# Attention stage of a four-layer graph network: order of ScalarE's copies and rows, place of the third mean and third norm

## What was changed

ScalarE's pass: the first query-key copy comes ahead of the next unit's rows, these rows are written in two halves, the second of them between the two rounded relations, and the copy of the first values (`move_v(k, 0)`) comes ahead of the third norm's squares. The third mean (`nmean`) is made by ScalarE. VectorE inverts the third norm behind the second mask, aggregates the second norm's statistics ahead of the hits, and waits for its own sums further down.

```diff
-            def rows_b(k):
+            def rows_b(k, b):
                 act.wait_ge(ln_shift[2], k)
                 stand_alone(act, "act")
-                for i in range(UT):
+                for i in range(b * NT, (b + 1) * NT):
                     ins = act.activation(xn_b[:, i, :], x_all[:, UT * k + i, :], ACT.Identity,
                                          scale=rstd[:, 2, i:i + 1], bias=shift[:, 2, i:i + 1])
-                ins.then_inc(ln_rows[2], 1)
+                if b == UB - 1:
+                    ins.then_inc(ln_rows[2], 1)
+
+            def mean(k):
+                act.wait_ge(x3_added, UB * (k + 1))
+                act.activation(nmean[:], sums[:], ACT.Copy, scale=-1.0 / D).then_inc(ln_moments[3], 1)
...
             def phase_b(k, final=None):      # ScalarE
+                move_qk(k, 0)
                 if nxt:
-                    rows_b(k + 1)
-                move_qk(k, 0)
+                    rows_b(k + 1, 0)
                 move_qk(k, 1)
                 if nxt2:
                     move_q(k + 2)
+                move_v(k, 0)
+                mean(k - 1)
                 spread(3, k - 1)
-                move_v(k, 0)
-                for b in range(UB):
-                    high_relations(k, b)
+                high_relations(k, 0)
+                if nxt:
+                    rows_b(k + 1, 1)
+                high_relations(k, 1)
                 move_v(k, 1)
...
             def add_ffn(k):                  # VectorE
                 for b in range(UB):
                     add_ffn_half(k, b)
-                dve.wait_ge(x2_added, UB * (k + 1))
...
                     ins.then_inc(x3_added, 1)
-                dve.wait_ge(x3_added, UB * (k + 1))
...
-            def finish(k):
-                add_att(k)
-                mean(3, k)
...
             def phase_b(k, final=None):      # VectorE
-                finish(k - 1)
+                add_att(k - 1)
                 low_qk(k, 0)
                 low_qk(k, 1)
...
                 mask_relations(k, 0)
-                scale_and_shift(3, k - 1)
                 low_v(k, 0)
                 mask_relations(k, 1)
+                scale_and_shift(3, k - 1)
                 if more:
                     add_magic(k + AHEAD)
...
                 if nxt2:
+                    dve.wait_ge(x2_added, UB * (k + 3))
                     statistics(2, k + 2)
+                    aggregate(2, k + 2)
                 if after(k, 2):
                     hits(k - 2)
-                if nxt2:
-                    aggregate(2, k + 2)
-                if after(k, 2):
                     first_hits(k - 2)
                 if nxt2:
                     scale_and_shift(2, k + 2)
```

More of the change, by code:

```diff
@@ L695, in _ @@
             move_v(0, 1)
-            rows_b(1)
+            for b in range(UB):
+                rows_b(1, b)
             square_relations(0, True)
@@ L1589, in _ @@
             mask_relations(0, 0)
+            dve.wait_ge(x2_added, UB * 2)
             moments(2, 1)
@@ L1596, in _ @@
             add_ffn(2)
+            dve.wait_ge(x2_added, UB * 3)
             moments(2, 2)
@@ L1651, in _ @@
             add_att(UNITS - 1)
+            dve.wait_ge(x3_added, UB * UNITS)
             moments(3, UNITS - 1, nth=0)
```

## The program it belongs to

```python
def _L0_ffn_ref(x, weight):          # codes: x rounded to 8-bit floats
    x_scale = FP8_MAX / jnp.maximum(x_amax, 1e-12)
    x_fp8 = jnp.clip(x2d * x_scale, -FP8_MAX, FP8_MAX).astype(jnp.float8_e4m3fn)
    ...
def _L1_gnn_ref(neuron_states, adjacency, Wq, Wk, Wv):
    q = jnp.einsum('bnd,ed->bne', neuron_states, Wq)
    k = jnp.einsum('bnd,ed->bne', neuron_states, Wk)
    v = jnp.einsum('bnd,ed->bne', neuron_states, Wv)
    rel = jnp.einsum('bnd,bmd->bnm', q, k)
    rel = adjacency.T[None, :, :] * rel
    rel = rel / jnp.linalg.norm(rel, axis=2, keepdims=True)
    return jnp.einsum('bnm,bmd->bnd', rel, v)

x = x + _L0_gnn_ref(_layernorm(x, axis=-1), adj, L0_gnn_weight, L0_gnn_bias)
x = x + _L0_ffn_ref(_layernorm(x, axis=-1), L0_ffn_weight)
x = x + _L1_gnn_ref(_layernorm(x, axis=-1), adj, L1_gnn_Wq, L1_gnn_Wk, L1_gnn_Wv)
x = x + _L1_ffn_ref(_layernorm(x, axis=-1), L1_ffn_W, L1_ffn_b)
```

## Baseline

| What | Before |
|---|---|
| median of three runs | 474.01 us |
| profiled execution, its own time | 469.94 us |
| its span | 468.1 us |
| TensorE matmul busy (PE) | 418.7 us, 89% |
| VectorE busy (DVE) | 400.1 us, 85% |
| ScalarE busy (ACT) | 319.2 us, 68% |
| GpSimd busy (POOL) | 260.4 us, 56% |
| chain that ended last | PE 35%, DVE 31%, issue 13%, ACT 9%, DMA 5%, POOL 3% |

### One profiled run, no edit

How to read it: one execution, slowest core, us unless ns; L and a number is a source line. 1 busy time by engine, 2 the same in 40 slices (tenths; PEclk the granted TensorE clock), 3 DMA queues, 4 the chain that set the end, 5 groups by cost and what they waited for, 6 DMA issues and landing times.

```text
span 468.1 us, 9599 instructions
## 1 busy us (share of the span) xinstructions
PE 418.7 (89%) x2760; PEld 367.4 (78%) x2760; DVE 400.1 (85%) x1123; ACT 319.2 (68%) x773; POOL 260.4 (56%) x267
## 2 busy tenths in 40 slices
PE   6999999999976989999899898998998989668990
PEld 6887878878865978888889897998898989665540
DVE  3889999999889798899989989899899789895740
ACT  1277878787734377777797888887978887544850
POOL 2433242423201757897799799897997636705205
PEclk9899999999999899999999999999999999969996
DMA  8877000000000000101101110011011111011000
GB/s 256 280 216 232 13 0 0 0 0 0 1 1 0 1 1 3 45 0 45 45 0 45 45 45 18 27 45 45 0 45 45 46 46 36 20 36 48 7 1 12
DMA packets 19493, 20.47 MB, mean 44 GB/s; under 512 B 856, under 2 KB 19344, under 8 KB 19344
## 3 DMA queue, kind: packets, MB, share of 16 engines
q1 hardware_dynamic: 18400, 19.38, 12.6%
q10 hardware_dynamic: 688, 0.66, 0.6%
q0 software_dynamic: 384, 0.19, 0.2%
HBM read 11.74 MB, written 8.49 MB: 43 GB/s over the span
## 4 chain that ended last, share of the span: by engine, by line
PE 35%; DVE 31%; issue 13%; ACT 9%; DMA 5%; POOL 3%; DVEq 2%; SPq 1%; ACTq 0%; POOLq 0%
DVE stats L1172 6%; PE psum L956 6%; DMA x_all<-in_x 5%; PE psum L935 4%; PE psum L969 4%; PE psum L945 4%; DVE amax_u L1295 3%; PE psum L898 3%; DVE x_all L1287 3%; ACT buf_n L634 3%; DVE buf_t L1367 2%; PE psum L816 2%; PE psum L1060 2%; DVE buf_r L1441 2%; DVE xn_t_low L1218 2%
## 5 line engine op out<-in xcount | busy, mean ns | idle before, releaser
L421 POOL TENSOR_TENSOR x_all<-x_all,q_rows 128x1024 f32 (+1 forms) x16 | 37.9, 2371 | 80.9 <-DVE buf_n L1196 43.7
L476 POOL TENSOR_TENSOR rel_low<-buf_r,rel_high 128x256 fp32r<-128x256 f32 x64 | 58.8, 942 | 36.4 <-ACT rel_high L657 36.1
L569 ACT ACTIVATE xn_all<-x_all,shift,rstd (+1 forms) x120 | 62.2, 594 | 1.4 <-DVE shift L1214 1.1
L558 ACT ACTIVATE xn_all<-x_all,nmean (+1 forms) x120 | 59.6, 501 | 1.9 <-DVE nmean L1202 0.5
L1172 DVE BATCH_NORM_STATS2 stats<-x_all 128x6 f32 (+1 forms) x132 | 46.0, 408 | 7.1 <-DMA x_all<-in_x 6.7
L462 POOL TENSOR_TENSOR x_all<-x_all,xn_all (+1 forms) x32 | 42.5, 1349 | 14.3 <-DVE v_high L1710 12.2
L454 POOL TENSOR_TENSOR q_rows<-buf_t,buf_m 128x512 bf16<-128x512 f32 x30 | 39.9, 1350 | 9.5 <-DVE buf_t L1367 9.5
L634 ACT ACTIVATE buf_n<-x_all,shift,rstd 128x256 f32 (+1 forms) x60 | 31.2, 591 | 10.3 <-DVE shift L1211 10.2
L657 ACT CAST rel_high<-buf_r 128x512 fp32r<-128x512 f32 x32 | 19.9, 621 | 26.0 <-DVE buf_r L1441 25.9
L831 PE MATMUL psum<-adj_t,buf_n 128*128 128x256 f32 x128 | 31.3, 400 | 3.7 <-DVE buf_n L1196 3.7
L831 PEld LDWEIGHTS psum<-adj_t,buf_n 128*128 128x128 f32 x128 | 24.9, 199 | 9.7 <-issue 6.3
(11 more groups left out here) (226 smaller groups left out, 1272.8 us busy)
## 6 DMA issues: line engine op xcount, KB each, us to landing
x_all<-in_x SPq DMA_DIRECT2D x16, 512.0 KB, 4.5
out<-x_all SPq DMA_DIRECT2D x16, 512.0 KB, 2.9
mlp_sb<-in_mlp SPq DMA_DIRECT2D x1, 1255.5 KB, 11.9
adj_t<-in_adj_turned ACTq DMA_DIRECT2D x1, 256.0 KB, 4.4
gnn_w_sb<-in_gnn_w ACTq DMA_DIRECT2D x1, 256.0 KB, 6.4
q_t<-in_wv_turned SPq DMA_DIRECT2D x1, 256.0 KB, 8.9
ffn_w_sb<-in_ffn_w SPq DMA_DIRECT2D x1, 256.0 KB, 9.1
buf_r<-in_wq SPq DMA_DIRECT2D x1, 256.0 KB, 7.8
```

Source lines behind the costliest of these rows:

```text
L421: pool.tensor_tensor(unit(x_all, k), unit(x_all, k), bias_bc.unsqueeze(1).to_broadcast([P, UT, D]), ALU.add).then_inc(bias_added, 1)
L476: ins = pool.tensor_tensor(rel_t[1][:, b, m], rel_32[:, b, m], rel_t[0][:, b, m].bitcast(F32), ALU.subtract)
L558: ins = act.activation(xn_all[:, UT * k + i, :], x_all[:, UT * k + i, :], ACT.Square, bias=nmean[:, i:i + 1], accum_out=squares[:, i:i + 1])
L569: ins = act.activation(xn_all[:, UT * k + i, :], x_all[:, UT * k + i, :], ACT.Identity, scale=rstd[:, n, i:i + 1], bias=shift[:, n, i:i + 1])
```

## On the chip

Faster: a run takes 2.6% less time than it did.

The kernel takes 459.85 us (median of four runs, 459.43 to 461.49) against 473.0 us of the kernel before in the same comparison (four runs, 470.8 to 474.63). The ratio is 0.9736, with a 95% interval of 0.9697 to 0.9775: 13 us faster. The profiled execution after took 460.23 us.

The account below looks back on a forecast made before the run. The prediction took TensorE as nearly always busy, idling mostly for ScalarE's late codes: 4.9 us in four waits plus one or two of 1.2 us, about 6.5 us, less some returning, leaving 5.5 us: 468.5 us, range 463.5 to 473.0 us.

Parts of the forecast that it names:

- the one that was forecast: Attention stage: ScalarE writes four rows (2.08 us) and two key copies (1.04 us) before the codes; TensorE idled 1.22 us.
- it took 5.5 us from the median of before: Whole kernel: the net gain left from about 6.5 us of waits after some return as smaller waits, giving 468.5 us.
- That the codes would end before TensorE comes for them, and the wait of 1.2 us go: ScalarE's codes, ending at 321.65 us before, should end near 320.2, ahead of TensorE, which was done at 320.57.
- That a sooner aggregate on VectorE would bring the rows forward by about half a microsecond: VectorE aggregates before the hits, which brings the rows' shift forward by about half a microsecond more.
- That the other two rows and the mean would land in gaps of ScalarE: Rows fit between the rounded relations (idle 0.7 to 0.9 us), ending 326.8 against TensorE's 326.97; mean a small ScalarE operation.
- the estimated 0.2 to 0.3 us: ScalarE: estimated cost of the small operation that makes the mean after it leaves VectorE, 0.2 to 0.3 us.
- the forecast's way to the other side: Second row pair late, TensorE waiting in some 14 units by half of 1.04 us: about 481 us; slower 0.08.
- That four waits after 250 us, and one or two before, make about 6.5 us: TensorE's waits for codes: four between 250 and 410 us, 4.9 us together, plus one or two of 1.2 us earlier.
- That some of it, about 1 us, would come back as smaller waits: Some of the 6.5 us of TensorE's waits was expected back as smaller waits, leaving a 5.5 us gain.

## Afterwards

### Why the prediction was right in its mechanism and wrong in its size

The main cause of the 13 us is the one that was forecast: ScalarE wrote four rows of the next unit and two copies before the codes that TensorE waited for. With ScalarE's order changed alone, the kernel took 463.93 instead of 474.15 us, 10.2 us less, and TensorE's waits for the codes were gone. With everything but that order, it took 479.0 us, 1.1% more than before. A rival lay near: in two traces of the kernel before, VectorE's hits (a comparison that it makes ahead of the next shift) took twice as long in exactly the units that were long. But long hits are not needed for a long unit: with everything but ScalarE's order changed, every unit took over 16.3 us with hits of 0.60 us.

The forecast of 468.5 us (463.5 to 473.0) was right on the direction and the wait, and too timid by 8.7 us. Of these, 4.1 us lie in its base: it took 5.5 us from the median of before (474.01 us), while the waits were counted in a quicker execution (469.94 us). Another 4.2 us lie in the size: between the two profiled executions the change is worth 9.7 us. The last 0.4 us is that the profiled execution after was slower than its median. Step by step:

- That the codes would end before TensorE comes for them, and the wait of 1.2 us go: right on the wait, but not with time to spare. In the trace after TensorE starts 0.13 us behind the end of the codes, the same distance as in the kernel before where it had waited for them. They come just in time.
- That a sooner aggregate on VectorE would bring the rows forward by about half a microsecond: not borne out as a gain. With this move alone the kernel took 474.81 us against 474.15, and TensorE still waited for the codes eleven times, 14.3 us.
- That the other two rows and the mean would land in gaps of ScalarE: right for the whole change, with hardly a margin: TensorE turns the second pair of rows 0.15 to 0.18 us behind its end, and where it had to wait for these rows, it started 0.13 us behind them. The mean took ScalarE 0.21 us, in the estimated 0.2 to 0.3 us. The fit hangs on the rest of the change: with only ScalarE's order and the mean moved, TensorE waited 0.6 us for these rows in each of ten units and the kernel took 466.77 us. That is the forecast's way to the other side, seen on the chip, though it did not make the kernel slower than before.
- That four waits after 250 us, and one or two before, make about 6.5 us: this is the step that failed, a term of the sum that was mis-sized. The trace of before has three waits before 250 us, seven in all, 8.4 us together; and a unit with such a wait was 16.0 to 16.4 us long against 14.94, so it cost 1.1 to 1.45 us, about 1.35 on average, and not 1.2. The loop became 9.26 us shorter between the two traces. Nor was the count fixed: a second trace of the same program has nine long units. That the slower executions have still more long units is argued, not shown: no trace was taken of one. It fits a kernel in which every loop unit was long (the one with the aggregate alone moved), which took 474.81 us.
- That some of it, about 1 us, would come back as smaller waits: this failed for the whole change: TensorE shows no idle time from 200 to 350 us, and a unit takes 14.94 to 14.97 us there. It holds for ScalarE's order alone, which left units of 15.7 to 15.9 us in about half of the places.
- What the forecast left out is the second pace-setter, VectorE. It priced the mean only as a small operation on ScalarE and gave its leaving VectorE nothing. But with the mean put back on VectorE and all else changed, the kernel took 469.86 us: it stood 1.24 us long in front of the low part of the query-key product, and TensorE waited for that part ten times, 7.2 us. So ScalarE's order takes away the first limit, the late codes, and the other moves together take away the second, for some further 3 to 4 us (the ratio is 0.9798 with the order alone and 0.9736 with the whole, from different comparisons, with intervals that overlap).

The parts do not add up. Without ScalarE's order the rest loses 1.1%; with it, the rest gains about 0.6%. The mean on ScalarE added to the order alone gives 466.77 us, some 3 us worse than the order alone (463.93 us), yet taking it out of the whole loses 9 to 10 us. What makes the mean pay must lie in the other moves: the third norm behind the second mask, the aggregate, the first values or the shifted waits. Which of them was not tried.

### What to carry to other kernels

When several engines pass one unit around, look for the circle that closes on itself (here shift, rows, codes, relations, masks, next shift) and compare its length with the busiest engine's work in a unit: 16.35 us stood against 14.96 us, and what opened it was ScalarE's order (a key copy and two rows taken out from between the shift and the codes), not a sooner aggregate in VectorE's part of it. Count a periodic wait over the whole loop, price it by the length of the unit with and without it, and mind that another execution may have another number of them. Before calling 0.13 us between two engines a margin, look how long the second takes to start when it really waits for the first. Moves that buy nothing alone, or lose, can be what lets another move pay in full.

### What the runs showed of the hardware

The same VectorE operation, with the same shapes, had more than one duration. Between the traces the mean of four numbers took 0.17 to 1.24 us, the hits 0.52 to 1.19 us, the scale-and-add of the codes 1.27 to 1.86 us, and the exponents 0.68 to 1.57 us. In the kernel with ScalarE's order and the mean moved, the last three of these cost VectorE 2.0 us more in each unit (0.59, 0.57 and 0.88 us over their durations after the change), and units took 15.7 us. Operations that read a PSUM operand did not vary: the attention's sums took 0.48 us each and the masks 0.68 to 0.69 us throughout. GpSimd, working from SBUF alone, was busy for 132 of 150 us in the loop before.

The traces show that the long durations go with GpSimd's operations. The scale-and-add and one of GpSimd's subtractions for the relations begin within 0.05 us of each other. Two units of the kernel before (timeline):

```profile
263.85 1.28 DVE L1367 SCALAR_TENSOR_TENSOR buf_t<-xn_all,fscale,buf_m 128x1024 f32<-128x1024 f32 x1
263.89 1.83 POOL L476 TENSOR_TENSOR rel_low<-buf_r,rel_high 128x256 fp32r<-128x256 f32 x1
...
278.94 1.85 DVE L1367 SCALAR_TENSOR_TENSOR buf_t<-xn_all,fscale,buf_m 128x1024 f32<-128x1024 f32 x1
278.97 0.74 POOL L476 TENSOR_TENSOR rel_low<-buf_r,rel_high 128x256 fp32r<-128x256 f32 x1
```

When one of the two is short, the other is long. It is so in all 55 units from 195 to 365 us of five traces: either 1.27 to 1.28 us on VectorE and 1.83 to 1.84 us on GpSimd, or 1.84 to 1.86 and 0.73 to 0.74 us. In the other three traces GpSimd's subtraction began 0.05 to 0.13 us behind, and VectorE's operation took 1.27 us in every unit. Likewise the hits ended 0.28 to 0.29 us behind the end of the GpSimd operation that was running when they began, in all 86 units of eight traces, whether they took 0.52 or 1.19 us. This reads as one engine's operation holding the other's until it ends; a run with GpSimd's operations taken away or moved, which would show it outright, was not made.

The Trainium skill, GPSIMD Engine Reference, section Specifications, says that GpSimd's SBUF interfaces are shared with VectorE, with contention for VectorE instructions that have two SBUF inputs or run in a two-port mode. The traces agree for the hits and the scale-and-add, which have two SBUF inputs, and for the PSUM readers, which kept 0.48 and 0.68 to 0.69 us. The mean and the exponents have one SBUF input; that they ran in a two-port mode is shown by no trace here.
